# Expert combine in 12 groups of two tiles, weight rounding and row statistics in the stage before, output stored in six parts

## The chip, the cores and the metric

The kernel runs on one core of a Trainium2 chip as one program. TensorE (PE) multiplies, VectorE (DVE) and ScalarE (ACT) do elementwise work and read PSUM, GpSimd (POOL) does some elementwise work and issues the indirect DMAs, SyncE (SP) issues most other DMAs. Each engine runs its own list of instructions in order and waits on semaphores. The metric is device time in microseconds (us).

## The reference

The input is 4 sequences of 750 rows; inside, rows are 256 wide. Cut to what matters, the reference computes

```python
h = ewma(x) @ W.T + b                       # token mix
h = h + attention(layernorm(h))             # one head, rotary positions
u = layernorm(h)                            # first layer
hd = u + rmsnorm(causal_attention(u, 16 heads) @ wo)
dense = hd + rmsnorm(silu(hd @ w1) * (hd @ w3) @ w2)
p, e = top_k(softmax(u @ router_w), 2)      # 8 experts, 2 for a row
moe = rmsnorm(p[0] * expert[e[0]](u) + p[1] * expert[e[1]](u))
h = h + dense + moe
h = h + local_attention(layernorm(h))       # second layer: 16 heads, window 128
u = layernorm(h)
h = h + qlinear(gelu(qlinear(u, w1, b1)), w2, b2)

def qlinear(x, w, b):                       # integers by the greatest absolute value
    sx, sw = max(abs(x)) / 127, max(abs(w)) / 127
    return (round(x / sx) @ round(w / sw).T + b) * (sx * sw)
```

## The kernel before

The state `h` stays in SBUF as 24 tiles of 125 rows by 256. The program is a chain of blocks; the engines meet at the end of each.

- **a** `stage_tok_attn`: token mix and attention of one head.
- **b** `stage_heads(local=False)`: attention of 16 heads, router, and the rows written to `scratch_slots` in expert order.
- **c** `stage_ffn` / `ffn_program`: the dense FFN in 24 units (6 chunks of 4 tiles, 4 slices of the hidden width each). Units 0 to 7 come first, then 54 expert tiles of 128 rows, then units 8 to 23. An expert tile is loaded by SP (`x_rows`, 4 buffers), turned (`T1`, L1685), multiplied, and stored by SP (`out_rows`). SP's list is: load of tile j+4 (after `T1(j)`), store of tile j (after its copy `ocp`), and so on. In units 8 to 23 POOL gathers each row's two expert results back (48 indirect DMAs, L1867), and DVE, ACT and POOL weigh, normalise and add them in 6 groups of 4 tiles at the units in `MOE_AT`. POOL also raises to the power -1/2 for the rms norms (`root`, L1850; `moe_root`, L1854).
- A block `give_back`, in which POOL clears 53 semaphores one by one.
- **d** `stage_heads(local=True)`: local attention. Both calls of `stage_heads` begin with a block that loads weights (SP), splits them (DVE, L853 to L861), and then a block of steps in four batches, which `Trips` sets in order by due times. Step `norm` takes the row statistics (DVE), the power (POOL, L1173) and the normalised rows `u` (DVE, L1247). After its first power POOL fills the constant parts of `v_ext` and `k_st` (L1176 to L1180). Step `wo` adds the attention result to `h` (DVE, L1443).
- **e** `stage_quantised`: loads the two weight matrices, takes row statistics and `u` of all 24 tiles, the greatest absolute values of both weights and of `u`, rounds all three (scale and add a large constant on ACT, subtract it on DVE), turns them on PE, then per chunk of 500 rows 8 products with gelu (ACT) and the maxima of the result (DVE, L2239), then the second product. There ACT shifts a chunk (L2128), DVE makes the integers (L2250), PE multiplies, POOL adds the scaled `b2` to `h` (L2100) and DVE adds the product (L2259).
- A last block stores `h` in one DMA of 3 MB (L2307).

## Time and profile before

| what | us |
|---|---|
| median of three runs | 2019.85 (2017.98 to 2026.34) |
| profiled execution | 2026.32 |
| its span | 2024.5 |
| stage a ends, b begins | 282.67, 283.29 |
| c's first load | 929.81 |
| c's last addition, d's first load | 1407.31, 1411.78 |
| d ends, e begins | 1861.72, 1862.35 |
| e's last addition, store issued | 1996.67, 1997.16 |

Over the span PE is busy 73%, DVE 57%, ACT 35% and POOL 15%. Such shares mix stages; the rows below are read stage by stage. In a row of the timeline the bracket says how long the engine had been idle before it and for what it waited. In a row of groups, the idle time and its causes stand behind the second bar.

### The profile page before, as it was taken

How to read it: one execution, taken by the hardware profiler on the slowest of the kernel's cores; microseconds unless marked ns; L12 is line 12 of the kernel's file. 1: busy time of each engine (PE TensorE's matmuls, PEld its weight loads, DVE VectorE, ACT ScalarE, POOL GpSimd, SP SyncE). 2: the span in 40 equal slices, each digit the busy share in tenths (PEclk: the TensorE clock that was granted, in tenths of full speed). 3: DMA queues.
4: the chain of work that ended last, by engine and by line, in shares of the span. 5: the costliest groups of instructions: out<-in, count | busy, mean ns of one | idle time of the engine just before them, and what ended most of it. 6: DMA issues, size and time to landing. Idle time of an engine off the chain costs nothing. (4 is left out here: it accounts for less than half of the span.)

```text
span 2024.5 us, 32403 instructions
## 1 busy us (share of the span) xinstructions
PE 1484.2 (73%) x10894; PEld 1159.3 (57%) x10894; DVE 1161.9 (57%) x2480; ACT 703.6 (35%) x1409; POOL 311.4 (15%) x222
## 2 busy tenths in 40 slices
PE   3578855989789788883978779585258988997353
PEld 2577744566466465542866668474246867785223
DVE  3666545766756767733633332275655766665774
ACT  0122221444444444442533332242022333343491
POOL 0111104112021023000000005600402010100111
PEclk8788876889889789895989999798677999899777
DMA  2000005234142152107112223300154152411001
GB/s 88 0 1 1 0 27 155 60 109 107 32 144 74 32 163 74 32 1 235 58 65 77 70 71 82 95 1 23 62 138 138 48 144 59 136 36 46 0 0 61
DMA packets 100032, 139.01 MB, mean 69 GB/s; under 512 B 30171, under 2 KB 88929, under 8 KB 99745
## 3 DMA queue, kind: packets, MB, share of 16 engines
q1 hardware_dynamic: 86433, 122.92, 20.8%
q0 software_dynamic: 12672, 13.45, 2.5%
q8 instruction: 93, 1.52, 0.3%
q10 hardware_dynamic: 768, 0.58, 0.1%
q14 instruction: 66, 0.54, 0.1%
HBM read 74.96 MB, written 61.27 MB: 67 GB/s over the span
## 5 line engine op out<-in xcount | busy, mean ns | idle before, releaser
L1143 ACT ACTIVATE b_probs<-b_ps 125x500 f32<-125x500 f32 (+1 forms) x352 | 187.4, 568 | 154.0 <-PE b_ps L1019 137.7
L1393 DVE TENSOR_REDUCE b_neg<-b_ps 125x1 f32<-125x500 f32 (+3 forms) x304 | 183.7, 645 | 77.8 <-PE b_ps L985 67.1
L979 PE MATMUL b_ps<-b_k_st,b_q_st 96*125 96x500 bf16 (+3 forms) x512 | 151.3, 340 | 48.9 <-DMA b_k_st<-scratch_stacks 21.9
L1143 ACT ACTIVATE d_probs<-d_ps 125x504 f32<-125x504 f32 (+1 forms) x176 | 100.5, 589 | 164.4 <-PE d_ps L1019 161.4
L1015 PE MATMUL b_ps<-b_q_st,b_k_st 99*125 99x500 bf16 (+3 forms) x512 | 147.9, 341 | 12.5 <-ACT b_probs L1143 10.2
L1393 DVE TENSOR_REDUCE d_neg<-d_ps 125x2 f32<-125x504 f32 (+2 forms) x176 | 116.7, 679 | 57.8 <-PE d_ps L982 50.8
L979 PEld LDWEIGHTS b_ps<-b_k_st,b_q_st 96*125 96x125 bf16 x512 | 74.3, 150 | 89.9 <-DVE b_neg L1393 30.1
L167 PE MATMUL c_ps<-c_hd,c_dw_hi 128*128 128x500 f32 x192 | 78.6, 410 | 64.2 <-DVE c_ag L1904 34.1
L979 PE MATMUL d_ps<-d_k_st,d_q_st 96*125 96x252 bf16 (+2 forms) x384 | 97.9, 289 | 33.7 <-DMA d_k_st<-scratch_stacks 29.8
L1015 PE MATMUL d_ps<-d_q_st,d_k_st 99*125 99x252 bf16 (+2 forms) x384 | 92.8, 278 | 16.0 <-ACT d_probs L1143 7.3
L1015 PEld LDWEIGHTS b_ps<-b_q_st,b_k_st 99*125 99x125 bf16 x512 | 69.2, 147 | 56.3 <-ACT b_probs L1143 39.0
L1038 PE MATMUL b_ps<-b_probs,b_v_ext 125*32 125x238 f32 (+6 forms) x1408 | 100.5, 401 | 0.2
L982 PE MATMUL d_ps<-d_mask_q,identb 125*125 125x252 bf16 (+2 forms) x384 | 95.0, 281 | 0.0
L167 PE MATMUL c_ps<-c_ew_hi,c_g_hi 128*128 x216 | 81.5, 377 | 17.1 <-issue 12.3
L1867 POOL DMA_INDIRECT c_rows<-scratch_slot_out,slot x48 | 59.9, 1248 | 218.7 <-DMA scratch_slot_out<-c_obufs 204.4
L1019 PE MATMUL d_ps<-d_mask_k,identb 125*125 125x252 bf16 (+2 forms) x384 | 90.6, 272 | 0.0
L979 PEld LDWEIGHTS d_ps<-d_k_st,d_q_st 96*125 96x125 bf16 x384 | 55.8, 148 | 48.6 <-DMA d_k_st<-scratch_stacks 30.1
L1019 PE MATMUL b_ps<-b_mask_k,identb 125*125 125x125 bf16 x384 | 82.6, 232 | 0.0
L167 PEld LDWEIGHTS c_ps<-c_hd,c_dw_hi 128*128 128x128 f32 x192 | 38.1, 198 | 73.3 <-DVE c_dw_lo L1898 30.5
L985 PE MATMUL b_ps<-b_mask_q,identb 125*125 125x125 bf16 x384 | 77.9, 236 | 0.0
L168 PE MATMUL c_ps<-c_hd,c_dw_hi 128*128 128x500 f32 x192 | 77.7, 405 | 0.0
L169 PE MATMUL c_ps<-c_hd,c_dw_lo 128*128 128x500 f32 x192 | 77.4, 403 | 0.0
(371 smaller groups left out, 4073.1 us busy)
## 6 DMA issues: line engine op xcount, KB each, us to landing
scratch_stacks<-b_part SPq DMA_DIRECT2D x48, 375.0 KB, 4.7
scratch_stacks<-d_part SPq DMA_DIRECT2D x48, 375.0 KB, 4.4
b_q_st<-scratch_stacks SPq DMA_DIRECT2D x16, 562.5 KB, 5.1
b_k_st<-scratch_stacks SPq DMA_DIRECT2D x16, 562.5 KB, 6.8
d_q_st<-scratch_stacks SPq DMA_DIRECT2D x16, 562.5 KB, 4.9
d_k_st<-scratch_stacks SPq DMA_DIRECT2D x16, 562.5 KB, 6.5
c_xrows<-scratch_slots SPq DMA_DIRECT2D x54, 128.0 KB, 2.0
c_ew_raw<-in_L_ffn_ew_dram SPq DMA_DIRECT2D x24, 256.0 KB, 6.5
```

Of the source, the lines that this page charges most:

```text
L167: eng.matmul(out, lhs[0], rhs[0], start=first, stop=False)
L168: eng.matmul(out, lhs[0], rhs[1], start=False, stop=False)
L169: return eng.matmul(out, lhs[1], rhs[0], start=False, stop=last)
L979: mm = pe.matmul(out, q_st[0:STACK, hh, i * TT:(i + 1) * TT], k_st[0:STACK, hh, k0:k0 + n], start=True, stop=True)
L982: mm = pe.matmul(out, identb[:TT, :TT], mask_q[:, mc:mc + n], start=False, stop=True, skip_group_check=True)
L985: mm = pe.matmul(out[:, n - TT:n], identb[:TT, :TT], mask_q[:], start=False, stop=True, skip_group_check=True)
L1015: mm = pe.matmul(out, k_st[0:ROWS, hh, j * TT:(j + 1) * TT], q_st[0:ROWS, hh, q0:q0 + n], start=True, stop=True)
L1019: mm = pe.matmul(out[:, 0:w], identb[:TT, :TT], mask_k[:, 0:w], start=False, stop=True, skip_group_check=True)
L1038: mm = pe.matmul(ps[32 * e:32 * e + 32, 4 + bank, a0 - s0:a1 - s0], v_ext[:, j, g * HG + e, :], probs[:, (g * NT + j) % 2, e, a0 - q0:a1 - ...
L1143: act.activation(dst, second_out(x, unit), ACT.Exp).then_inc(c["exp"].sem, 1)
L1393: dve.tensor_reduce(dst, ps[:TT, bank, 0:per * n].rearrange("p (m n) -> p m n", n=n), AX_X, ALU.max, negate=True).then_inc(free_sem(t, p), 1)
L1867: pool.indirect_dma_start(rows[k][:, i], None, scratch["slot_out"], bass.IndirectOffsetOnAxis(ap=slot[:, k, i:i + 1], axis=0))\
```

## The change

- **c, loads**: six buffers of `x_rows` where there were four, so that SP asks for tile j+6 after `T1(j)`.
- **c, combine**: 12 groups of 2 tiles (`GT`), one in each of the units 10 to 21. POOL issues the gathers of groups 0 to 2 in unit 8 and those of one more group in each unit from 9 to 17. `moe_finish` scales both tiles before it adds them, without the chained waits.
- **c, start**: DVE waits for the small constants (`const_in`) in `finish(0)`, no more before its first work.
- **Blocks**: `give_back` is gone. Semaphores of a and c are cleared by POOL in the first block of the stage behind. The last block is gone, and blocks end without POOL's drain.
- **b and d, start**: the filling of `k_st` and `v_ext` moves to POOL in the first block, where weights load.
- **d**: in batch 0, eight steps load the transposed weights of e (the host now gives `w1` and `w2` transposed) in pieces of 512 KB on ACT's queue. DVE takes the absolute maxima, POOL the maximum over rows, ACT shifts four pieces, POOL subtracts the constant. After each `wo`, DVE takes the statistics, the maximum and the minimum of the tile's rows. A step `final` in each batch gathers mean and rstd.
- **e**: the greatest |u| follows from each row's extremes, mean and rstd. Chunks are normalised, rounded and turned two ahead of the products, and loops are written out. Maxima are taken over four slices at a time (L2238 after). `b2` enters as a product of 96 rows. The second product goes in halves of a chunk, and SP stores each chunk after its additions (6 DMAs of 500 KB).

```diff
+GATHERS = 12
+GT = NTILES // GATHERS
+GOT = 6
+GATHER_AT = {8: range(0, 3), **{n: range(n - 6, n - 5) for n in range(9, 18)}}
+MOE_AT = {n: n - 10 for n in range(10, 22)}
+XB = 6
...
             def x_rows(j):
-                if j >= 4:
-                    sp.wait_ge(s["t1"], j - 3)
-                sp.dma_start(xrow[j % 4], scratch["slots"][bass.ds(row_of(j), P)]).then_inc(x_in[j % 4], 16)
+                if j >= XB:
+                    sp.wait_ge(s["t1"], j - XB + 1)
+                sp.dma_start(xrow[j % XB], scratch["slots"][bass.ds(row_of(j), P)]).then_inc(x_in[j % XB], 16)
...
             for n in range(PRE_UNITS, UNITS):
-                if n < PRE_UNITS + GATHERS:
-                    g = n - PRE_UNITS
-                    for i in range(g * CT, (g + 1) * CT):
+                for g in GATHER_AT.get(n, ()):
+                    for i in range(g * GT, (g + 1) * GT):
...
             def finish(c):
                 dve.wait_ge(s["rms_ok"], c + 1)
+                if c == 0:
+                    dve.wait_ge(s["const_in"], 32)
...
-            dve.wait_ge(s["const_in"], 32)
             make(0)
...
+            @block.gpsimd
+            def _(pool):
+                pool.memset(k_st[STACK:ROWS], 1.0).then_inc(set_const, 1)
+                pool.wait_ge(set_const, 1)
+                pool.memset(v_ext[:, :, :, HD:2 * HD], 0.0).then_inc(set_const, 1)
...
+                for sem in used:
+                    pool.sem_clear(sem)
...
+        if local:
+            steps_of_batch += over(0.1, 3.9, [(name, (k,)) for k in range(8) for name in ("w8_in", "w8")])
+            steps_of_batch += [(GROUPS + ROWS_OUT_BY + 0.01, ("final", ()))]
...
+                elif kind == "w8_in" and isinstance(t, int) and t == 0 and which == 0:
+                    (k,) = args
+                    if k:
+                        act.wait_ge(q["w_used"], k)
...
+                        pool.wait_ge(q["w_shift"], k - 3)
+                        pool.tensor_scalar(q["wq"][:, (k - 4) // 2, k % 2 * PIECE:(k % 2 + 1) * PIECE], q["raw"][:], -ROUND,
+                                           None, ALU.add).then_inc(q["w_used"], 1)
...
                     dve.sem_inc(free_sem(t, p), 1)
+                    dve.bn_stats(q["stats"][:, i], h[:, tile, :]).then_inc(c["f_row"].sem, 1)
+                    for k, op in enumerate((ALU.max, ALU.min)):
+                        dve.tensor_reduce(q["ext_now"][:, k, i:i + 1], h[:, tile, :], AX_X, op).then_inc(c["f_row"].sem, 1)
...
+            rows = out.rearrange("b (i p) d -> p (b i) d", p=TT)
+            for c in range(NCH):
+                sp.wait_ge(s["added"], CT * (c + 1))
+                sp.dma_start(rows[:, c * CT:(c + 1) * CT], h[:, c * CT:(c + 1) * CT]).then_inc(s["stored"], 16)
...
+            for c in range(NCH):
+                if c + 2 < NCH:
+                    normalise(c + 2)
+                if c + 1 < NCH:
+                    turned(c + 1)
+                if c + 2 < NCH:
+                    integers(c + 2)
+                extremes(c)
...
+            hid_integers(0)
+            for c in range(NCH):
+                if c + 1 < NCH:
+                    hid_integers(c + 1)
+                add(c)
```

The first place is POOL's list in c's last phase, before: `c_rms` is the power of the dense FFN's norm, `c_rms_m` that of a combine group, and the DMAs are the gathers.

```order
L588 UNCONDITIONAL_BRANCH
L1846 UNCONDITIONAL_BRANCH
L1850 TENSOR_TENSOR c_rms<-c_rms,c_half 125x4 x2
L1867 DMA c_rows<-scratch_slot_out,slot 125x256 x48
L1850 TENSOR_TENSOR c_rms<-c_rms,c_half 125x4
L1854 TENSOR_TENSOR c_rms_m<-c_rms_m,c_half 125x4 x3
```

After the change the same place begins so:

```order
L583 UNCONDITIONAL_BRANCH
L1905 UNCONDITIONAL_BRANCH
L1909 TENSOR_TENSOR c_rms<-c_rms,c_half 125x4 x2
L1925 DMA c_rows<-scratch_slot_out,slot 125x256 x20
L1913 TENSOR_TENSOR c_rms_m<-c_rms_m,c_half 125x2
L1925 DMA c_rows<-scratch_slot_out,slot 125x256 x4
```

The 48 gathers that stood in one piece ahead of the third `c_rms` are now 20, then four ahead of each further `c_rms_m`.

The second place is POOL's list from the end of c to d's first steps, before (ISA x53 are the cleared semaphores, `d_rot` and `d_part` are rotary steps):

```order
L1850 TENSOR_TENSOR c_rms<-c_rms,c_half 125x4 x2
L1516 UNCONDITIONAL_BRANCH
L93 UNCONDITIONAL_BRANCH
L96 ISA x53
L92 UNCONDITIONAL_BRANCH
L1166 UNCONDITIONAL_BRANCH
L1173 TENSOR_TENSOR d_rstd<-d_rstd,d_half 125x6
L1176 MEMSET d_v_ext 125x96x16
L1178 MEMSET d_v_ext 125x96
L1180 MEMSET d_k_st 3x12000
```

And after the change:

```order
L1575 UNCONDITIONAL_BRANCH
L861 UNCONDITIONAL_BRANCH
L863 MEMSET d_k_st 3x12000
L865 MEMSET d_v_ext 125x96x16
L867 MEMSET d_v_ext 125x96
L869 ISA x55
L801 UNCONDITIONAL_BRANCH
L1185 UNCONDITIONAL_BRANCH
L1192 TENSOR_TENSOR d_rstd<-d_rstd,d_half 125x6
L1201 TENSOR_TENSOR d_rot<-d_prod 128x750
```

The three fills stand ahead of the clears and ahead of the first power, and the branches into a block of its own for the clears are gone.

The third place is DVE's list from d's last tiles into e, before (`d_o` is the attention result over its sum, `h` the state):

```order
L1433 RECIPROCAL d_rden<-d_ps 125x16
L1435 TENSOR_TENSOR d_o<-d_ps,d_rden 125x256
L1443 TENSOR_TENSOR h<-d_ps,h 125x256 x3
L588 UNCONDITIONAL_BRANCH
L2175 UNCONDITIONAL_BRANCH
L2195 BN_STATS e_stats<-h 125x6 x6
L2198 BN_AGGR e_mv<-e_stats 125x2 x6
```

After, from the last tile's addition on (`q_` tiles live through d and e, `e_far` are distances of a row's extremes from its mean in units of rstd):

```order
L1468 TENSOR_TENSOR h<-d_ps,h 125x256
L1472 BN_STATS q_stats<-h 125x6
L1474 TENSOR_REDUCE q_ext_now<-h 125x1 x2
L1478 MEMSET d_waiter 125x1
L1480 BN_AGGR q_mv_now<-q_stats 125x2 x6
L1482 TENSOR_SCALAR q_ve<-q_mv_now 125x6
L1483 COPY q_mv<-q_mv_now 125x12
L1484 COPY q_ext<-q_ext_now 125x2x6
L1486 COPY q_rstd<-q_ve 125x6
L583 UNCONDITIONAL_BRANCH
L2202 UNCONDITIONAL_BRANCH
L2242 TENSOR_TENSOR e_far<-q_ext,q_mv 125x24
```

Statistics stand behind each addition in d, and e no longer begins with those of 24 tiles.

## Rows read from the trace of the kernel before

**Rows 1.** Windows by stage: length, busy us (instructions) of each engine, clock, DMA

```profile
1034.00:1224.00 190.00, 151.65 (x825) 123.43 (x824) 62.66 (x153) 70.76 (x206) 0.00 (x0) 0.95 0.22 71
1224.00:1401.00 177.00, 140.77 (x775) 122.65 (x773) 89.07 (x194) 54.44 (x139) 69.01 (x57) 0.91 0.19 50
1672.00:1766.00 94.00, 83.95 (x742) 67.85 (x741) 61.36 (x131) 31.74 (x59) 13.38 (x7) 0.91 0.34 93
```

**Rows 2.** Timeline of c's start: start, us, engine, line, idle before it

```profile
934.69 1.57 ACT L1751 ACTIVATE c_dw_hi<-c_dw_raw 128x1024 fp32r<-128x1024 f32 x2 [9.91 <-DMA c_dw_raw<-in_L_ffn_w_dram]
...
946.75 2.96 DVE L1898 TENSOR_TENSOR c_dw_lo<-c_dw_raw,c_dw_hi 128x1024 fp32r<-128x1024 f32 x3 [21.44 <-DMA c_ff_w<-in_L_ffn_ff_norm_w_dram]
948.03 0.79 PE L167 MATMUL c_ps<-c_hd,c_dw_hi 128*128 128x500 f32 x1 [30.07 <-DVE c_dw_lo L1898]
```

**Rows 3.** Waits of PE in the expert tiles: total, times, longest

```profile
PE c_ps L1685 <- DMA c_xrows<-scratch_slots: 25.5, 25, 2.8
```

**Rows 4.** Timeline of PE there: first matmuls of two tiles in a row

```profile
1049.53 0.49 PE L167 MATMUL c_ps<-c_ew_hi,c_g_hi 128*128 x1 [0.47 <-issue]
...
1052.09 0.48 PE L167 MATMUL c_ps<-c_ew_hi,c_g_hi 128*128 x1
```

**Rows 5.** Waits of PE and DVE in c's last phase

```profile
PE c_ps L167 <- DVE c_ag L1904: 34.1, 7, 22.4
DVE c_ps L1920 <- POOL c_rms L1850: 27.1, 3, 24.8
```

**Rows 6.** Groups of POOL in c's last phase: busy, mean ns, idle before

```profile
L1867 POOL DMA_INDIRECT c_rows<-scratch_slot_out,slot x48 | 59.9, 1248 | 218.7 <-DMA scratch_slot_out<-c_obufs 204.4 <-issue 14.3
```

**Rows 7.** Timeline of d's first block: its first load

```profile
1411.78 1.44 SPq L814 DMA_DIRECT2D d_pv_sb<-in_L_attn_Wqkv_dram  x3
```

**Rows 8.** Timeline of d's start: weights split, first rows normalised, POOL's fill

```profile
1422.80 1.89 DVE L857 TENSOR_TENSOR d_w_lo<-d_o,d_w_hi 128x512 fp32r<-128x512 f32 x3
...
1429.23 12.93 DVE L1247 TENSOR_SCALAR d_u<-h,d_mv,d_rstd 125x256 f32<-125x256 f32 x6 [1.44 <-POOL d_rstd L1173]
1430.93 10.12 POOL L1180 MEMSET d_k_st<- 3x12000 bf16 x1
```

**Rows 9.** Groups of DVE in d: statistics of a tile

```profile
L1236 DVE BATCH_NORM_STATS2 d_stats<-h 125x6 f32 x12 | 4.1, 411 | 4.6 <-issue 4.6
```

**Rows 10.** Timeline of d's end, DVE

```profile
1861.30 0.42 DVE L1443 TENSOR_TENSOR h<-d_ps,h 125x256 f32<-125x256 f32 x1 [0.44 <-PE d_ps L1065]
```

**Rows 11.** Timeline of e up to the last maximum, DVE

```profile
1873.29 2.02 DVE L2202 TENSOR_SCALAR e_u<-h,e_mv,e_rstd 125x256 f32<-125x256 f32 x6 [1.39 <-POOL e_rstd L2088]
1875.35 1.75 DVE L2205 TENSOR_REDUCE e_peak_u<-e_u 125x6 f32<-125x1536 f32 x1
...
1912.65 0.68 DVE L2232 TENSOR_SCALAR e_u<-e_u 125x1024 f32<-125x1024 f32 x1
1913.25 2.45 DVE L2226 CAST e_uT<-e_ps 128x1000 bf16<-128x1000 f32 x2
...
1952.45 5.29 DVE L2239 TENSOR_REDUCE e_peak_h<-e_hid  x8 [1.40 <-ACT e_hid L2123]
```

**Rows 12.** Timeline of e's second product and store: ACT, POOL, DVE, SP's queue

```profile
1959.01 21.23 ACT L2128 ACTIVATE e_hid<-e_hid,e_inv  x6 [2.12 <-DVE e_inv L2191]
1965.21 17.57 POOL L2100 TENSOR_TENSOR h<-h,e_b2s 125x2048 f32<-125x2048 f32 x3 [6.79 <-issue]
1966.32 5.55 DVE L2250 TENSOR_SCALAR e_qh<-e_hid 128x4000 bf16 x1 [1.41 <-ACT e_hid L2128]
...
1986.38 2.23 DVE L2250 TENSOR_SCALAR e_qh<-e_hid 128x4000 bf16 x1
1988.53 1.65 DVE L2259 SCALAR_TENSOR_TENSOR h<-e_ps,e_out_scale,h 125x256 f32 x4
...
1997.16 0.29 SPq L2307 DMA_DIRECT2D out_dram<-h  x1
```

**Rows 13.** DMA issues: operation, count, KB each, median us to landing

```profile
c_hd<-scratch_hdT SPq DMA_DIRECT2D x12, 500.0 KB, 5.5
```

More of the change, by code:

```diff
@@ L1623, in _ @@
             sp.wait_ge(cleared, 16)
-            for j in range(4):
+            for j in range(XB):
                 x_rows(j)
@@ L2061, in stage_quantised @@
-        block = stack.enter_context(nc.Block())
+        mv, ext, rstd, scale, inv, top = (q[n] for n in ("mv", "ext", "rstd", "scale", "inv", "top"))
+        W1, W2, U, HID = range(4)
+        UPB, HALF_K = 6, FC // 2
+        names = ("loaded zeroed peaked topped scaled normed u_shift u_int u_turned u_ready biased up_mm gelu hid_peak "
+                 "rows_ok q_shift q_ready down_mm added linked stored").split()
+        s = {n: m.sem(f"e_{n}") for n in names}
+        block = stack.enter_context(nc.Block(no_gpsimd_drain=True))
@@ new lines, in _ @@
+            pe.wait_ge(s["gelu"], NCH * FC)
+            pe.wait_ge(s["rows_ok"], 1)
+            pe.wait_ge(s["zeroed"], 2)
+            for c in range(NCH):
+                for half in range(2):
+                    pe.wait_ge(s["q_ready"], 2 * c + half + 1)
+                    for i in range(CT):
+                        if c >= 2 and half == 0:
+                            pe.wait_ge(s["added"], (c - 2) * CT + i + 1)
+                        acc = ps[:TT, CT * (c % 2) + i, 0:D]
+                        if half == 0:
+                            pe.matmul(acc, ones[:], b2_rows[:], start=True, stop=False)
+                        for k in range(half * HALF_K, (half + 1) * HALF_K):
+                            mm = pe.matmul(acc, qh[:, c % 2, k, i * TT:(i + 1) * TT], w2T[:, k, :], start=False,
+                                           stop=k == FC - 1)
+                        if half == 1:
+                            mm.then_inc(s["down_mm"], 1)
@@ L2216, in _, with normalise @@
-            for k, w in ((W1, flat_hid[:, 0:FC * D]), (W2, flat_hid[:, FC * D:2 * FC * D])):
-                dve.wait_ge(w_shift, k + 1)
-                dve.tensor_scalar(w, w, -ROUND, None, ALU.add).then_inc(w_int, 1)
+                link(dve.reciprocal(inv[:, col], scale[:, col]))
+                dve.sem_inc(s["scaled"], 1)
+            def normalise(c):
+                for i in range(c * CT, (c + 1) * CT):
+                    dve.tensor_scalar(u[:, i], h[:, i, :], mv[:, i, 0:1], rstd[:, i:i + 1], ALU.subtract, ALU.mult)\
+                       .then_inc(s["normed"], 1)
@@ new lines, in integers, with turned, extremes @@
+            def integers(c):
+                dve.wait_ge(s["u_shift"], c + 1)
+                rows = u[:, c * CT:(c + 1) * CT, :]
+                dve.tensor_scalar(rows, rows, -ROUND, None, ALU.add).then_inc(s["u_int"], 1)
+            def turned(c):
+                dve.wait_ge(s["u_turned"], c + 1)
+                dve.tensor_copy(uT[:, :, c * CN:(c + 1) * CN], ps[:, UPB:UPB + KC, 0:CN]).then_inc(s["u_ready"], 1)
+            def extremes(c):
+                for half in range(2):
+                    k0, k1 = half * HALF_K, (half + 1) * HALF_K
+                    dve.wait_ge(s["gelu"], c * FC + k1)
+                    dve.tensor_reduce(peak_h[:, c, k0:k1], hid[:, k0:k1, c * CN:(c + 1) * CN], AX_X, ALU.max,
+                                      apply_absolute_value=True).then_inc(s["hid_peak"], 1)
@@ L2235, in _ @@
[L2235 to L2242 removed]
+            normalise(1)
@@ L2267, in _, with hid_integers @@
-            integers(NCH // 2 - 1, 1)
-            for par in range(2):
-                add(NCH // 2 - 1, par)
-            dve.wait_ge(added, ADDED_FIRST + NTILES)
+            def hid_integers(c):
+                for half in range(2):
+                    k0, k1 = half * HALF_K, (half + 1) * HALF_K
+                    dve.wait_ge(s["q_shift"], 2 * c + half + 1)
+                    if c >= 2:
+                        dve.wait_ge(s["down_mm"], CT * (c - 1))
+                    dve.tensor_scalar(qh[:, c % 2, k0:k1], hid[:, k0:k1, c * CN:(c + 1) * CN], -ROUND, None, ALU.add)\
+                       .then_inc(s["q_ready"], 1)
@@ L2279, in audio_tower @@
         ready = keep.sem("const_ready")
-        stored = keep.sem("stored")
-        with nc.Block() as block:
+        with nc.Block(no_gpsimd_drain=True) as block:
             @block.gpsimd
```

471 lines of the change are left out of this document (214 added, 257 removed).

## The prediction

> **What bounds the kernel now.** I read the windows by stage first, then for each stage the waits of the engine that works most, and then the timeline where a long wait ends. No engine bounds the whole: each stage has its own limit.
>
> In the expert tiles of c, PE works 151.65 of 190.00 us [rows 1]. The list of its waits gives 25.5 us, in 25 pieces, to the rows that SP loads [rows 3]. A tile without such a wait takes 1052.09 - 1049.53 = 2.56 us [rows 4], while 54 tiles in 190.00 us are 3.52 each [rows 1]. The late load thus costs more than its listed wait, since the pipeline behind it refills.
>
> In c's last phase PE works 140.77 of 177.00 us [rows 1]. It waits 34.1 us for DVE, 22.4 of them at once, and DVE in turn waits 24.8 us for POOL's `c_rms` [rows 5]. POOL issues gathers meanwhile, 48 in (59.9 + 14.3), or 1.55 us each [rows 6].
>
> At the start of c, the splitting of weights on DVE waits until 946.75 for `c_ff_w`, which it does not use, and PE starts at 948.03, while ACT's high part was made from 934.69 on [rows 2]. At the start of d, six normalisations take 12.93 us, beside POOL's 10.12 us fill of `k_st` [rows 8]. Six alike take 2.02 us in e, with no fill running [rows 11].
>
> In d itself PE works 83.95 of 94.00 us of a batch, DVE 61.36 [rows 1]: PE bounds it, DVE has some 33 us of room. In e the engines take turns: from d's last addition (1861.30 + 0.42) [rows 10] to the shift of the second product at 1959.01 [rows 12] lie 97.3 us. Then 37.7 us of second product follow to 1996.67, and the store issued at 1997.16 [rows 12] ends with the span at 2024.5: 27.3 us with nothing beside it.
>
> **The change, part by part.** All of it goes against the profiled execution, 2026.32 us. The median of the runs lies 6.5 below, less than my range's width, and I leave the sum as it is.
>
> - *Six row buffers.* A load goes out two tiles, some 5 us, earlier than it did, and the longest wait was 2.8 [rows 3], so the wait should go. What is late next is PE itself. I take 2.65 us a tile: 54 x (3.52 - 2.65) = **-46**. Bounds: 25.5 if only the listed waits go, 54 x 0.96 = 52 if every tile is the clean one.
> - *Combine.* The first power of a group now stands behind 20 gathers, 20 x 1.55 = 31 us, where `c_rms` stood behind 48, 74 us. PE's work is 140.77 / 16 = 8.8 us a unit; the first gather can go only when the expert results are stored, one unit in, so the power comes about 40 us into the phase. DVE asks for it at the end of the third unit, at 26 to 29: a stall of 10 or so instead of 22.4. Thereafter POOL has 4 x 1.55 = 6.2 us of gathers a unit and keeps up. The other 11.7 us of the wait came with groups of four tiles; now every unit has one of two, which I count as fitting in DVE's room except where the dense norm falls in the same unit; 10 us remain. 36.2 idle becomes 20: **-16** (bounds 5 and 30).
> - *Start of c.* DVE can begin when ACT has made its first part, 934.69 + 1.57 / 2, instead of 946.75, and PE 1.3 us later; the second slice's parts come later, so not all is kept: **-9.5** (7 to 10.5). The constants are then waited for in `finish(0)`, after 6 units, long landed.
> - *Clears.* From 1407.31 to d's first load at 1411.78 [rows 7] lie 4.47 us, two block changes of about 0.63 (table) among them. One change stays: **-3.8**. The 53 clears, about 3.2 us, now run in d's first block.
> - *Fills.* In b and d the six normalisations should fall from 12.93 to 2.02: 10.9 each. The first block of d lasted from 1411.78 to the end of the split, 1422.80 + 1.89 [rows 8], 12.9 us. Fill, two small ones and clears are about 10.1 + 1.7 + 3.3 = 15.1 on POOL, so this block grows by about 2.4; DVE's split may meet the fill's last part. I take 8.5 each: **-17** (10 to 21).
> - *Rounding and statistics out of e.* Start to first turned chunk I count 8 us: four tiny linked steps, a maximum, one normalise of four tiles (4/6 x 2.02 = 1.35), a shift, integers and turn. Then DVE has per chunk 1.35 + 0.68 + 2.45 / 2 [rows 11] and two maxima of 2000 columns. Eight of 500 take 5.29, or 0.66 each, one of 1536 takes 1.75, so 1.05 ns a column and 2.24 for 2000: together 7.75 us. Four such chunks, two shorter ones (5.7 and 4.5), 2.5 for the rows of `b2` and some 3 for the last gelus are 47; with the 8 and 1.3 for the last scale it is 56 instead of 97.3: **-40** (30 to 46).
> - *Second product.* ACT needs 21.23 / 6 = 3.54 a chunk. DVE needs 2.23 + 1.65 = 3.9, and 5.55 instead of 2.23 while POOL's add runs [rows 12]; the add is gone. PE gets 24 more products. I take 4.3 a chunk and 2.9 for the first half: 28.7 instead of 37.7: **-9** (0 to 13).
> - *Store.* Five of six parts go while later chunks are multiplied. After the last addition one part of 500 KB remains; loads of that size land after 5.5 [rows 13]; with issue and end I take 7 to 8 for 27.8: **-20**. A last block less is **-0.5**.
> - *Added work in d.* A tile gets statistics, 4.1 / 12 = 0.34 [rows 9], and two extremes of 256 columns, 0.41 each by the same slope: 1.16, or 28 us in 24 tiles; four finals of 2.5 and the weights' maxima (5.6) make it 43 on DVE. The cover is DVE's room beside PE. In a middle batch I count 3 of 9.5 exposed, +9 for three. Batch 0 has the weights too: +4, between 0 and 12. At the end nothing covers: DVE was idle 0.44 before the last addition [rows 10], and about six tiles' statistics with the last final follow: +8.5. **+21.5** (8 to 43).
>
> On batch 0: POOL subtracts the constant in four pieces of 1024 columns. One add of 2048 took 17.57 / 3 = 5.9 us [rows 12], so a piece costs up to 2.9. The normalisation of 12.93 against 2.02 shows that POOL's work can hold DVE for its whole length [rows 8, 11]. The Trainium skill (SBUF — State Buffer, Who interferes with whom) says that of a DVE instruction in a two-port mode and a GpSimd instruction the one that starts first keeps the shared pair for its whole length. By that rule each piece could hold DVE once, 4 x 2.9 = 12, and the sum would be 1894. That is the bound of 12 for batch 0. Against it stands that 13.38 us of POOL's rotary work in a batch leave PE at 83.95 of 94.00 [rows 1], so I keep 4.
>
> Sum: 2026.3 - 46 - 16 - 9.5 - 3.8 - 17 - 40 - 9 - 20 - 0.5 + 21.5 = **1886**.
>
> **The rivals.**
>
> *DVE becomes the bound in d.* If none of its 43 us is covered, the sum is 1886 + 21.5 = 1908. For it speaks that DVE's maxima are what PE's next scores wait for; against it, the 33 us of room in a batch [rows 1].
>
> *The combine only moves its queue, and the expert tiles keep their refills.* The gathers still stand ahead of the first power; if c's last phase gains nothing (+16) and the tiles win the listed 25.5 alone (+20), it is 1922. For it speaks that twice as many, smaller groups touch every unit; against it, the shorter queue of 31 us.
>
> *The parts of the store are slower than the whole.* If each needs its 5.5 us after the one before [rows 13], six take 33 us from the first chunk's end, about 7 into the second product: they end at 40, some 11 after the last addition, +4. With PE pacing the halves at today's 37.7 in all (+9) it is 1899. Beside this stands the Trainium skill (DMA: Bandwidth & Descriptors, Rules for kernel authors), which asks for at least 1 MiB a DMA. By that rule the split costs bandwidth. The trace agrees in sign: 3 MB in one piece took 27.3 us [rows 12], 4.6 for 500 KB against 5.5 for a transfer of 500 KB [rows 13].
>
> *The fills hold the split of weights instead.* Then the change does not do what it says at the starts of b and d: the 17 are lost, 1903.
>
> *Slower: PE's clock in d.* If DVE's extra steps break PE's runs, the granted clock could fall. All gains together are 162; d's four batches have about 4 x 84 = 336 us of PE work at 0.91 [rows 1]. This decides only when that work grows by 162, a factor 1.48, which is a mean clock of 0.61. Then about 2026, and below it slower; at 0.58 it is 2045. The windows shown stay above 0.9 in spite of their waits [rows 1].
>
> **How the numbers follow.** Forecast 0.60, with an own range of 1862 to 1908; DVE in d 0.13; combine 0.12; store 0.10; fills 0.03; clock 0.02. The low end lets the tiles, the combine and d come out half-way to their better bounds (3 + 7 + 7) and e at its own (11): 1858, rounded out to 1852. The high end takes in the combine rival at 1922 and a little: 1926. About 0.5%, or 10 us, is what a measurement of this kernel can tell from no change. Only the clock ends above that: faster 0.96, same 0.02, slower 0.02.
>
> **What would show it.** Tiles: no wait for `c_xrows`, 2.6 to 2.7 us from tile to tile. Combine: one wait for POOL of about 10 us in unit 10 and none above 6 later. Starts: PE's first product in c about 9 us after the first load of weights; six normalisations in about 2 us in b and d. d: batches of 97 us, not 105. e: the second product begins 56 us after the stage, chunks of 7.7. Store: span's end 6 to 8 us after the last addition. I am wrong if d grows by more than 43, if the tiles stay above 3 us, or if a stage a or b changes by more than the fills.

## The result and the profile after

The changed kernel takes 1912.43 us (median of four runs, 1908.81 to 1919.31) against 2023.09 of before beside it: a ratio of 0.9454 [0.9429, 0.9479]. Its profiled execution took 1908.81 us with a span of 1907.0, 117.5 less than before. The forecast of 1886 is 26 below the median, and 22.8 below the profiled execution (the sum started from the profiled execution of before). The outer range of 1852 to 1926 holds the result; the range of 1862 to 1908, given for the forecast itself, does not.

I set the marks of the stages side by side first, since that shows which terms to look at. These rows are of SP's queue after: the first loads of b, c and d, and the six stores.

```profile
288.91 0.40 SPq L812 DMA_DIRECT2D b_pv_sb<-in_L_ffn_wq_dram  x1
...
926.15 0.92 SPq L1648 DMA_DIRECT2D c_dw_raw<-in_L_ffn_w_dram  x2
...
1326.74 1.43 SPq L812 DMA_DIRECT2D d_pv_sb<-in_L_attn_Wqkv_dram  x3
...
1878.70 20.00 SPq L2123 DMA_DIRECT2D out_dram<-h  x6
```

And POOL's queue after, at the program's first pattern, at the first power of a combine group, at the fill and the first power of d, and at e's first maximum over rows.

```profile
8.30 0.28 POOL L2314 TENSOR_SCALAR_AFFINE_SELECT ident<-ident 128x128 f32<-128x128 f32 x1 [7.36 <-issue]
...
1196.00 0.74 POOL L1913 TENSOR_TENSOR c_rms_m<-c_rms_m,c_half 125x2 f32<-125x2 f32 x1
...
1326.74 10.09 POOL L863 MEMSET d_k_st<- 3x12000 bf16 x1 [3.56 <-POOLq L1575]
...
1345.34 1.32 POOL L1192 TENSOR_TENSOR d_rstd<-d_rstd,d_half 125x6 f32<-125x6 f32 x1 [6.69 <-DVE d_rstd L1267]
...
1802.39 0.10 POOL L2129 MEMSET e_peak_p<- 128x1 f32 x1 [0.58 <-POOLq L583]
...
1808.94 0.38 POOL L2133 PARTITION_ALL_REDUCE q_top<-e_peak_p  x1 [6.31 <-issue]
```

| stage | before | after | difference | forecast |
|---|---|---|---|---|
| a, to b's first load | 283.3 | 288.9 | +5.6 | 0 |
| b, to c's first load | 646.5 | 637.2 | -9.3 | -8.5 |
| c, to d's first load | 482.0 | 400.6 | -81.4 | -75.3 |
| d, to e | 450.6 | 475.7 | +25.1 | +13 |
| e, to the end | 162.2 | 104.6 | -57.6 | -69.5 |

Stages b and c are near the forecast, c with a gain that is 6 larger. Stage a, which the change hardly touches, became longer, and d and e each missed by 12.

**c.** PE's first product stands 8.68 us behind the first load (before 18.22), 9.5 less, and no wait for `c_xrows` is left. The rows are PE's timeline at the start, its instructions that read `c_xrows` (first and last start among them), and the waits of c's last phase.

```profile
934.83 0.76 PE L160 MATMUL c_ps<-c_hd,c_dw_hi 128*128 128x500 f32 x1 [20.53 <-DVE c_dw_lo L1949]
```

```profile
L1744 PE MATMUL c_ps<-ident,c_xrows x108: 272/273/299, 1007.3 to 1148.3; 128*128 128x128 f32 x108
its engine sat idle before it (us, times) until:
  DVE c_g_lo L2013: 0.8, 1
```

```profile
DVE c_rows L2002 <- POOL c_rms_m L1913: 20.6, 12, 11.4
PE c_ps L160 <- DVE c_ag L1955: 20.0, 4, 10.5
```

The 53 steps from 1007.3 to 1148.3 are 2.66 us each. From the first turned tile to unit 8 it is 148.1 us; before, the same stretch ran from 1021.0 to 1223.79, 202.8: a gain of 54.7. Not all of it is waiting that went away. The windows of before and of after over this stretch (columns as in [rows 1]) show that PE's own busy time fell from 159.42 us at a granted clock of 0.95 to 141.96 at 0.99:

```profile
1021.00:1223.79 202.79, 159.42 (x861) 129.33 (x859) 68.67 (x170) 75.04 (x221) 1.01 (x1) 0.95 0.21 67
```

```profile
1007.30:1155.41 148.11, 141.96 (x860) 123.79 (x859) 66.08 (x170) 72.25 (x221) 1.01 (x1) 0.99 0.28 90
```

In the last phase the stall of 22.4 in one piece [rows 5] became one of 10.5: DVE waits 11.4 for the power at 1196.00, which stands behind 20 gathers. The phase went from 177.2 to 164.4, with PE idle for 22.0 of it instead of 36.2.

**d.** The windows of after and of before run from power to power of `d_rstd` (L1192 after, L1173 before), the last one to e. They begin at the second power; the columns are those of [rows 1].

```profile
1411.96:1511.14 99.18, 84.32 (x757) 67.12 (x755) 65.29 (x126) 36.64 (x60) 25.20 (x13) 0.86 0.49 137
1511.14:1617.53 106.39, 91.64 (x829) 73.56 (x828) 72.95 (x166) 34.26 (x63) 14.81 (x9) 0.90 0.31 89
1617.53:1802.39 184.86, 161.33 (x1521) 126.90 (x1519) 123.82 (x298) 62.61 (x117) 17.38 (x10) 0.94 0.18 52
```

```profile
1504.30:1596.35 92.05, 80.96 (x759) 64.36 (x757) 60.33 (x119) 32.58 (x56) 13.38 (x7) 0.89 0.38 102
1596.35:1693.46 97.11, 86.83 (x830) 70.27 (x829) 66.34 (x137) 34.21 (x64) 13.38 (x8) 0.96 0.36 98
1693.46:1862.35 168.89, 157.82 (x1518) 125.12 (x1516) 103.85 (x211) 62.58 (x117) 13.38 (x7) 0.95 0.21 57
```

These three grew by 7.1, 9.3 and 16.0, in all 32.4. The first has the weights' pieces and no statistics, the other two have the statistics. The start of d gave 7.3 back: six normalisations take 2.03 us, not 12.93 [rows 8], and the fill lies under DVE's wait for loads. The rows are DVE's timeline there.

```profile
1335.71 3.77 DVE L851 TENSOR_SCALAR d_o<-d_pv_sb 128x256 f32<-128x256 f32 x6 [9.53 <-DMA d_sin<-in_sin_heads_dram]
...
1346.70 2.03 DVE L1272 TENSOR_SCALAR d_u<-h,d_mv,d_rstd 125x256 f32<-125x256 f32 x6 [1.44 <-POOL d_rstd L1192]
```

**e.** DVE's timeline after, from the stage's start to the last addition, and ACT's row of the second product:

```profile
1802.43 0.18 DVE L2242 TENSOR_TENSOR e_far<-q_ext,q_mv 125x24 f32<-125x24 f32 x1 [0.41 <-PEq L583]
...
1809.35 0.15 DVE L2216 TENSOR_SCALAR q_scale<-q_top 128x1 f32<-128x1 f32 x1 [4.55 <-POOL q_top L2133]
...
1814.05 1.20 DVE L2232 CAST e_uT<-e_ps 128x1000 bf16<-128x1000 f32 x1 [1.88 <-PE e_ps L2167]
...
1896.62 1.79 DVE L2291 SCALAR_TENSOR_TENSOR h<-e_ps,e_out_scale,h 125x256 f32<-125x256 f32 x4 [2.15 <-PE e_ps L2197]
```

```profile
1868.18 22.35 ACT L2157 ACTIVATE e_hid<-e_hid,q_inv 128x2000 f32<-128x2000 f32 x12 [3.43 <-DVEq L2218]
```

The second product begins 65.8 us after the stage where 56 were forecast. It ends 30.2 later, at 1896.62 + 1.79 = 1898.4, and the span ends 8.6 behind that, against 27.3 behind the store of before [rows 12].

### The profile page after: what moved, and what is told of

Read it like the earlier page. It is cut to its first block and busy times, and to the rows that moved or that the text cites. A ratio compares the mean times of both kernels' runs of the same rounds, so it can differ in the third digit from the quotient of the medians.

```text
span 1907.0 us, 32104 instructions
## 1 busy us (share of the span) xinstructions
PE 1471.0 (77%) x10886; PEld 1160.6 (61%) x10886; DVE 1140.2 (60%) x2529; ACT 692.1 (36%) x1404; POOL 309.2 (16%) x226
## 5 line engine op out<-in xcount | busy, mean ns | idle before, releaser
L984 PE MATMUL b_ps<-b_k_st,b_q_st 96*125 96x500 bf16 (+3 forms) x512 | 150.3, 338 | 46.8 <-DMA b_k_st<-scratch_stacks 20.5
L1020 PE MATMUL d_ps<-d_q_st,d_k_st 99*125 99x252 bf16 (+2 forms) x384 | 95.5, 284 | 24.6 <-DMA d_q_st<-d_negT 12.7
L160 PE MATMUL c_ps<-c_hd,c_dw_hi 128*128 128x500 f32 x192 | 78.6, 410 | 40.5 <-DVE c_dw_lo L1949 20.5
L987 PE MATMUL d_ps<-d_mask_q,identb 125*125 125x252 bf16 (+2 forms) x384 | 97.3, 286 | 0.0
L1020 PEld LDWEIGHTS d_ps<-d_q_st,d_k_st 99*125 99x125 bf16 x384 | 55.0, 145 | 37.2 <-ACT d_probs L1162 15.5
```

The source lines that it names most:

```text
L160: eng.matmul(out, lhs[0], rhs[0], start=first, stop=False)
L984: mm = pe.matmul(out, q_st[0:STACK, hh, i * TT:(i + 1) * TT], k_st[0:STACK, hh, k0:k0 + n], start=True, stop=True)
L987: mm = pe.matmul(out, identb[:TT, :TT], mask_q[:, mc:mc + n], start=False, stop=True, skip_group_check=True)
L1020: mm = pe.matmul(out, k_st[0:ROWS, hh, j * TT:(j + 1) * TT], q_st[0:ROWS, hh, q0:q0 + n], start=True, stop=True)
```

## The experiments

Totals are single runs unless rounds are named. Before took 2014 to 2020 us beside them.

**What makes POOL late at the first instruction: e1_lib_end and e2_drain.** Between max-over-rows instructions and others POOL's list has an instruction without operands, which the trace names. It takes 8 ns itself and stands ahead of the 6.31 us of idle time in e:

```profile
L2133 POOLq MODIFY_POOL_CONFIG  x2: 8/8/8, 1802.8 to 1802.9; - x2
```

The end of the list before, and of the changed kernel:

```
L2076 ISA e_top<-e_peak 128x1
L2100 ISA
L2100 TENSOR_TENSOR h<-h,e_b2s 125x2048 x3
L2017 UNCONDITIONAL_BRANCH
```

```
L2133 ISA
L2133 ISA q_top<-e_peak_p 128x1
L2133 ISA q_top<-e_peak_hid 128x1
L2083 UNCONDITIONAL_BRANCH
```

Before, the program went back to ordinary operations ahead of the add in e (6.79 idle there [rows 12]). The changed one ends on the maximum; my theory was that the next execution then begins with the change of code. e1_lib_end adds one small add behind it, e2_drain restores the drains at the ends of blocks.

```diff
+            pool.wait_ge(s["zeroed"], 3)
+            pool.tensor_tensor(home[:], home[:], home[:], ALU.add)
...
-        block = stack.enter_context(nc.Block(no_gpsimd_drain=True))
+        block = stack.enter_context(nc.Block())
```

> The changed kernel with one more addition of 128 numbers on POOL behind the last maximum over partitions. In the changed kernel POOL's first affine select waits 7.36 us for no other engine (0.50 before the change), and stage b begins at 288.9 instead of 283.3. Theory A: POOL needs a change of code between the maximum over partitions and its ordinary operations; the changed program ends behind such a maximum, so the next execution begins with the change back. Then here the affine select waits about 0.5 us, b begins near 282, the addition itself waits 6 to 7 us inside the second product where nobody waits for it, and the whole is about 7 us shorter. Theory B: the wait at the start comes from the blocks that end without POOL's drain. Then the start stays at 7 us and the time as it was.

> The changed kernel with POOL's drain at the end of every block, as it was before the change. Theory A (POOL's code has to be changed back at the start because the program ended with a maximum over partitions): the first affine select still waits about 7 us, the rest moves by under 2 us. Theory B (the missing drain causes the wait at the start): it waits 0.5 us and stage b begins near 283.

e1_lib_end: 1896.34 us (median of four, ratio to before 0.9395 [0.934, 0.945]); e2_drain: 1908.02. Rows of POOL's timeline of e1_lib_end, at the same first pattern and at the added instruction, then of e2_drain.

```profile
1.44 0.29 POOL L2318 TENSOR_SCALAR_AFFINE_SELECT ident<-ident 128x128 f32<-128x128 f32 x1 [0.50 <-POOL ident L2316]
...
1865.97 0.18 POOL L2137 TENSOR_TENSOR e_home<-e_home 128x1 f32<-128x1 f32 x1 [7.62 <-issue]
```

```profile
8.09 0.28 POOL L2314 TENSOR_SCALAR_AFFINE_SELECT ident<-ident 128x128 f32<-128x128 f32 x1 [7.15 <-issue]
```

One add of 128 numbers takes 6.9 us off the program's start, because the change of code (7.62) now lies beside the second product. The drains are not the cause: with them the wait at the start is still 7.15. Over all runs shown here the wait at the first pattern is 6.95 to 7.63 in the eight without the add and 0.49 or 0.50 in the five with it. Stage a as a whole takes 279.9 to 286.6 us in the five runs of this section that have the add, 286.0 to 293.7 in the eight that have not (the changed kernel among them): 282.9 against 289.0 in the mean. In e1_lib_end itself b begins at 286.6, where 282 was expected, and the median fell by 16 where about 7 was expected; in the profiled executions the spans differ by 9.3, most of it in b (3.7) and d (3.5), which the add does not touch. So the 6.9 at the first pattern are shown, that stage a as a whole becomes 6 shorter rests on the means, and the rest of the 16 is not explained. The Trainium skill (GPSIMD Engine Reference, Instruction dispatch) says that the first call to freshly loaded code costs about 6 us with no visible instruction. The idle time of 6.31 agrees; those of 7.36 and 7.62, ahead of ordinary operations, are more than a microsecond longer, and the run adds that the cost passes from one execution to the next.

**What the added work in d costs: e3_no_weights, e4_no_stats, e10_spread, e11_double.**

The first piece is e3_no_weights, the second e4_no_stats, which leaves out the step `final` too; e10_spread makes the instructions of the second piece single steps, placed by the third; e11_double adds the fourth.

```diff
-            steps_of_batch += over(0.1, 3.9, [(name, (k,)) for k in range(8) for name in ("w8_in", "w8")])
...
-                    dve.bn_stats(q["stats"][:, i], h[:, tile, :]).then_inc(c["f_row"].sem, 1)
-                    for k, op in enumerate((ALU.max, ALU.min)):
-                        dve.tensor_reduce(q["ext_now"][:, k, i:i + 1], h[:, tile, :], AX_X, op).then_inc(c["f_row"].sem, 1)
...
+            steps_of_batch += over(GROUPS + 0.5, GROUPS + 2.5, [("stat", (i, n)) for i in range(NT) for n in range(3)])
...
+                    for k, op in enumerate((ALU.max, ALU.min)):
+                        dve.tensor_reduce(q["again"][:, k, i:i + 1], h[:, tile, :], AX_X, op)
```

> The changed kernel without the loading and rounding of the last stage's weights in d: the weights are ones and their scales one, so the output is not the reference's. From the second to the third power of the row norm, batch 0 of d took 92.1 us before and 99.2 after the change. Theory A (the rounding of the weights and the row statistics both cost in batch 0): it falls to about 95, the three other batches stay as after the change (106.4 and 184.5 in sum). Theory B (row statistics alone make d longer): batch 0 stays near 99. If POOL's four pieces hold DVE, batch 0 falls below 94.

> The changed kernel without the row statistics and extremes in d: mean zero, rstd one and extremes one are filled in, so the output is not the reference's. Theory A (the statistics on DVE delay PE, break its runs and lower its clock): d's batch 1 falls from 106.4 to about 97 with the clock back from 0.90 to 0.96, the last two from 184.5 to about 169, batch 0 from 99.2 to about 95, in sum about 28 us less. Theory B (the longer d comes from somewhere else in the change, the loads of weights or the blocks): under 10 us less.

> The changed kernel with the row statistics of d as steps of their own: one DVE instruction at a time, spread over two groups instead of three in one piece behind each addition. The work is the same. After the change the third to the fourth power of d took 106.4 us and the rest of d 184.9, before 97.1 and 168.9, without statistics 97.8 and 165.8. Theory A (the piece of 1.1 us behind the addition stands before maxima that PE waits for): spread, most of it falls into DVE's waits: about 100 and 176. Theory B (DVE has no room to give, any microsecond on it lengthens d): as after the change, 105 and 184.

> The changed kernel with the two extremes of each tile taken twice in d, the second time into a tile that nobody reads: 0.73 us more on DVE for each of 24 tiles, 17.5 us in all. Theory A (what DVE gets in d lengthens d one for one, although it is idle a third of the time): the third to the fourth power of d goes from 106 to 110 or 111, the rest from 184.5 to about 197, the whole about 17 us longer. Theory B (DVE's waits cover additions, and the statistics cost by their first use): under 9 us in all.

The totals are 1898.18, 1876.66, 1906.93 and 1910.15. I compare windows of d, which the other stages can't shift. The first, from d's second power to the third, holds the weights' pieces and no statistics; the two behind it, to e, hold the statistics. The first window of e3_no_weights, and all three of e4_no_stats and of e11_double:

```profile
1411.54:1500.80 89.26, 79.75 (x759) 63.08 (x757) 60.33 (x119) 32.58 (x56) 13.34 (x7) 0.90 0.37 105
```

```profile
1413.39:1506.52 93.13, 78.00 (x757) 61.36 (x756) 64.72 (x126) 36.50 (x60) 25.20 (x14) 0.93 0.52 146
1506.52:1604.27 97.75, 87.82 (x829) 71.20 (x828) 66.24 (x137) 34.11 (x63) 13.43 (x8) 0.94 0.34 97
1604.27:1770.03 165.76, 155.91 (x1521) 124.74 (x1519) 103.96 (x211) 62.55 (x117) 13.37 (x8) 0.96 0.20 58
```

```profile
1409.17:1502.63 93.46, 77.89 (x757) 61.24 (x756) 64.61 (x126) 36.52 (x60) 25.20 (x13) 0.93 0.51 146
1502.63:1609.75 107.12, 89.42 (x829) 71.25 (x828) 77.07 (x178) 34.15 (x63) 14.80 (x8) 0.95 0.32 89
1609.75:1804.84 195.09, 164.04 (x1521) 129.50 (x1519) 135.28 (x334) 62.61 (x117) 17.39 (x11) 0.93 0.17 49
```

Seven runs have all of d's work as the change has it (the changed kernel and six runs of this section). Their two windows with the statistics take 289.3 to 291.3 us together, 290.1 in the mean. Their first window varies more, from 93.5 at a granted clock of 0.93 to 99.2 at 0.86 and 99.7 at 0.88, 97.2 in the mean.

*Weights.* Without them the first window takes 89.3, 8 less than that mean and 4 to 10 less than single runs. Their bounds were 0 to 12. It is also below the 94 that was to be the sign of POOL's pieces holding DVE, but the rows show no such hold as the fill's was: against e3_no_weights DVE's busy time in the changed kernel's window grows by 65.29 - 60.33 = 4.96, of which four maxima of the weights are 4.87, and no DVE instruction there takes over 1.8 us.

*Statistics.* Without them the two windows take 263.5, 26.6 less. Their DVE work is 1140.2 - 1114.1 = 26.1 us (busy time of the whole page with and without them), and DVE waits 5.2 more for the power in the four finals. So most of it came back as time, though DVE is idle for 33 us of the changed kernel's middle window. Spread, the same work takes 291.8: placing alone gains nothing. PE's busy time in the two windows is 253.0 with the statistics and 243.7 without, at a higher granted clock, so about a third of the cost lies in PE's own work and the rest in its waits.

*Extremes doubled.* This adds 1154.7 - 1140.2 = 14.5 us to DVE's busy time (not 17.5, since instructions that follow each other overlap) and 12.1 to the two windows: nothing clear in the middle one (107.1, against 105.0 to 107.0 in the seven runs), its full length in the last (195.1 against 182.5 to 184.9, for 11.5 more of DVE's work). That lies between the 17 and the 9 of the two theories. Why the middle window covers the second helping and not the first is open. So is a remainder: e4_no_stats takes 263.5 in the two windows where before takes 266.0.

**Where the lead ends: e12_ahead.** Each group of heads has its first steps at the time g - 1 - `AHEAD`, in units of a group; the change left `AHEAD` at the value of before. The run also has the edit of e6_e_start, below.

```diff
-        AHEAD, FIRSTS_BY, TURN_AT, MAX_IN_AT = (0.383, 0.673, 1.0, 1.148) if local else (0.219, 0.60, 0.783, 0.943)
+        AHEAD, FIRSTS_BY, TURN_AT, MAX_IN_AT = (0.45, 0.673, 1.0, 1.148) if local else (0.219, 0.60, 0.783, 0.943)
```

> The kernel of the run on the start of e, with the first products and maxima of a group of heads in d begun 0.45 of a group ahead instead of 0.383, so that DVE's row maxima are done earlier against the products that need them. In that run the third to the fourth power took 106.6 us and the rest of d 184.3; after the change PE waited 12.7 us for the small DMA of the negated maxima, before the change 5.3. Theory A (DVE's work stands in the chain maxima, turn, DMA, second product; more lead covers it): about 102 and 178, and the waits for that DMA under 6 us. Theory B (the banks of PSUM that are handed round tie DVE to PE at any lead): no change within 1.5 us, or longer.

It took 1879.78 us, 8 less than e6_e_start. One of PE's waits and DVE's longest of d in the changed kernel, and the first of them in e12_ahead:

```profile
PE d_ps L1020 <- DMA d_q_st<-d_negT: 12.7, 5, 4.4
...
DVE d_neg L1418 <- PE d_ps L987: 43.2, 64, 4.9
```

```profile
PE d_ps L1020 <- DMA d_q_st<-d_negT: 0.5, 2, 0.3
```

DVE waits for PE's scores (`d_neg`) and PE for DVE's turned maxima (`d_negT`): the two answer each other. PE's wait for the turned maxima is 12.7 in the changed kernel, 6.5 in e6_e_start, 0.2 without the statistics and 0.5 with the longer lead (2.9 in e14_best, below, which has that lead too). The two windows with the statistics, in e6_e_start and in e12_ahead:

```profile
1497.28:1603.91 106.63, 90.43 (x827) 71.77 (x826) 73.07 (x166) 34.15 (x63) 14.80 (x8) 0.93 0.31 89
1603.91:1788.23 184.32, 161.09 (x1522) 127.98 (x1521) 124.03 (x298) 62.60 (x117) 17.39 (x11) 0.94 0.18 52
```

```profile
1499.98:1602.38 102.40, 86.13 (x828) 69.99 (x827) 73.11 (x166) 33.88 (x63) 14.80 (x8) 0.97 0.32 93
1602.38:1781.13 178.75, 154.79 (x1518) 123.83 (x1516) 123.09 (x297) 62.31 (x117) 17.38 (x11) 0.97 0.19 54
```

They take 281.2 instead of 291.0, 8 below the least of the seven runs, and close to the 102 and 178 of theory A. But the time that PE is not busy in them stays the same, 40.2 against 39.4: other waits took the place of that for the turned maxima. What fell is PE's busy time, from 251.5 to 240.9, at a granted clock of 0.97 instead of 0.93 and 0.94. So the earlier start helps, and the chain of maxima, turn and DMA is no longer waited for; that PE waits less in all, as theory A has it, is not what the rows show. The statistics have not become free: 263.5 is still 18 lower.

**e's start: e6_e_start.** With e1_lib_end's add, the greatest |u| over the rows comes from a PE transpose, a DVE maximum and a product with ones, without POOL, and the rows of `b2` move ahead of the wait for ACT's shift.

```diff
+            pe.transpose(ps[:1, UPB, 0:P], peak_p[:], ident[:]).then_inc(s["across"], 1)
...
+            pe.matmul(ps[:, UPB + 1, 0:1], row[:], greatest[:], start=True, stop=True).then_inc(s["spread"], 1)
...
+                    dve.tensor_reduce(greatest[:], ps[:1, UPB, 0:P], AX_X, ALU.max).then_inc(s["most"], 1)
```

> The changed kernel with the extra POOL addition at the end, with the greatest |u| taken over the rows by a transpose on PE, a maximum on DVE and a product with ones that spreads it, instead of POOL's maximum over partitions, and with the seven steps for the rows of b2 ahead of the integers of the third chunk. After the change DVE waited 4.55 us for POOL's maximum, which itself waited 6.31 us for no other engine; from the stage's first row step (1802.43) to the first gelu (1817.70) lie 15.3 us, and to the last shift's start (1868.18) 65.8. Theory A (the change of POOL's code stands on the path at the start of e): about 5 us less to the first gelu, and with the b2 steps in a wait of DVE some 2 more to the shift: 58 to 60. Theory B (what follows waits anyway, for ACT and PE): 63 or more.

It took 1887.83 us. DVE's first step of e there, and the end of its maximum over rows, 3.2 us later (6.9 in the changed kernel):

```profile
1788.27 0.18 DVE L2261 TENSOR_TENSOR e_far<-q_ext,q_mv 125x24 f32<-125x24 f32 x1 [0.41 <-PEq L583]
...
1791.47 0.15 DVE L2235 TENSOR_SCALAR q_scale<-q_top 128x1 f32<-128x1 f32 x1
```

The second product begins 58.9 us after the stage instead of 65.8. POOL's change of code and the moved rows of `b2` are thus 6.9 of the 9.8 that the forecast missed here. The other 2.9 were not traced.

**Store and buffers: e7_store_whole, e8_four_bufs.**

```diff
-            for c in range(NCH):
-                sp.wait_ge(s["added"], CT * (c + 1))
-                sp.dma_start(rows[:, c * CT:(c + 1) * CT], h[:, c * CT:(c + 1) * CT]).then_inc(s["stored"], 16)
+            sp.wait_ge(s["added"], NTILES)
+            sp.dma_start(rows, h[:]).then_inc(s["stored"], 16)
...
-XB = 6
+XB = 4
```

> The changed kernel with the output stored in one DMA of 3 MB after the last addition. After the change 8.6 us lie between the last addition's end and the end of the span. If the six parts hide the store as the prediction says: 27 to 28 us here, the whole 19 to 20 longer. If the parts slow each other or the second product, the product gets shorter (30.2 us from the first shift to the last addition) and the whole grows by less than 15.

> The changed kernel with four buffers of x_rows instead of six. After the change the expert tiles take 148.1 us from the first turn to the first product of unit 8, before it 202.8. If the two more buffers are what saved it: about 200 here. If a part came from elsewhere in the change (the drained queue of POOL, an earlier start), clearly less, 160 to 190.

e7_store_whole took 1926.7 us. Its store is issued as follows, and the span ends at 1924.9, 27.4 later; the second product itself keeps its length (30.35). The split is worth 27.4 - 8.6 = 18.8. The whole is 17.9 longer than the profiled execution of the changed kernel and 14 longer than its median, where 19 to 20 was expected. The Trainium skill (DMA: Bandwidth & Descriptors, Rules for kernel authors) asks for 1 MiB or more a DMA for the greatest bandwidth; here six parts of 500 KB beat one of 3 MB, since five of them go beside work.

```profile
1897.48 0.30 SPq L2122 DMA_DIRECT2D out_dram<-h  x1
```

e8_four_bufs took 1954.38 us. Its instructions that read `c_xrows`:

```profile
L1744 PE MATMUL c_ps<-ident,c_xrows x108: 271/273/422, 1014.7 to 1199.8; 128*128 128x128 f32 x108
its engine sat idle before it (us, times) until:
  DMA c_xrows<-scratch_slots: 18.1, 24
```

From first to last it is 185.1 us against 141.0 with six buffers, so two buffers are worth 44, where the listed wait is 18.1. The window up to unit 8 and another of PE's waits in it say where the rest lies:

```profile
1014.70:1206.97 192.27, 155.45 (x860) 126.07 (x859) 68.53 (x170) 75.17 (x221) 1.01 (x1) 0.97 0.22 71
```

```profile
PE c_ps L160 <- issue: 13.1, 29, 0.6
```

Of the 44, 18.1 are the listed wait, 12.5 are short idle times ahead of the first product of a tile (0.6 with six buffers), and 13.5 are busy time of PE (155.45 at a granted clock of 0.97, 141.96 at 0.99). Up to unit 8 it is 192.3, a little above the 160 to 190 that were expected if a part of the gain came from elsewhere. Before took 202.8, 10.5 more with the same four buffers: mainly 7.4 more of the listed wait (25.5) and 4.0 more busy time of PE (159.42 at 0.95). Why the loads came later there I have not found.

**Gathers: e13_late.** One group of gathers in each unit from 8 to 19, on top of e6_e_start, so that 12 stand ahead of the first power and not 20.

```diff
-GATHER_AT = {8: range(0, 3), **{n: range(n - 6, n - 5) for n in range(9, 18)}}
+GATHER_AT = {n: range(n - 8, n - 7) for n in range(8, 20)}
```

> The kernel of the run on the start of e, with one group of the combine gathered in each of the units 8 to 19, instead of three in unit 8: 12 gathers stand ahead of the first power of a group, not 20. After the change the longest wait of PE in c's last phase was 10.5 us, for DVE, which waited for that power. Theory A (the gathers ahead of the power make that wait): the power comes 8 x 1.55 = 12 us earlier, the wait falls under 2 us, and the phase from 164.4 to about 155. Theory B (DVE's own work for the group makes it, or a group gathered later is not there in time): less than 4 us shorter.

It took 1887.27 us, but c fell to 390.1 us (402.1 in e6_e_start), and its last phase from 164.4 to 152.3. The first power of a group stands 29.7 us into the phase instead of 40.6. PE's longest wait for DVE is still 4.7, where under 2 was expected. Stages a, b and d were 3.9, 2.1 and 4.0 longer in this run, which hid the gain in the total.

**All together: e14_best**, with five rounds.

> The earlier start of e, the longer lead of d's first steps, and one group of gathers per unit, put together. Theory A (the gains lie in separate stages and add): c from its first load to d's first load about 390 us as with the late gathers alone (400.6 in the changed kernel), d's windows as with the longer lead, about 1870 us in all, ratio to before 0.924 to 0.930. Theory B (the clock or a wait behind takes a gain back): c stays at 396 or above, or d returns to its windows without the lead, and the total stays at 1877 or above.

1869.93 us (1868.32 to 1877.29), ratio to before 0.9289 [0.9263, 0.9314]. Its waits of c's last phase, PE and DVE:

```profile
PE c_ps L160 <- DVE c_ag L1955: 10.8, 3, 4.7
```

```profile
DVE c_rows L2002 <- POOL c_rms_m L1913: 10.0, 12, 0.8
```

c takes 389.6 us and d's two windows with the statistics 280.6. Against the changed kernel the span is 40.5 shorter: 5.8 in a, 1.2 in b, 11.0 in c, 14.7 in d and 7.8 in e. The gains lie in separate stages and add.

## Why the prediction came out as it did

| term | forecast | measured |
|---|---|---|
| row buffers, expert tiles | -46 | -54.7 |
| combine | -16 | -12.8 |
| start of c | -9.5 | -10.0 |
| clears | -3.8 | -3.9 |
| fills, b and d | -17 | -16.6 |
| e to the second product | -40 | -30.9 |
| second product | -9 | -7.4 |
| store and last block | -20.5 | -19.2 |
| added work in d | +21.5 | +32.4 |
| stage a | none | +5.6 |
| sum | -140.3 | -117.5 |

The start of c is measured here to the first turned tile. Before, that stood 91.2 us behind the first load, after the change 81.1.

- **Tiles.** The mechanism holds: the wait is gone, and a tile takes 2.66 where 2.65 was said. The size of before was too small. I divided a window of 190.00 us [rows 1] by 54, but it leaves out the first 13 us, from 1021.0 on; 53 steps in 193.8 are 3.66 each, and a gain of 1.00 for each of 54 is 54 of the 54.7. That lies above the forecast's own bound of 52. e8_four_bufs puts 44 of it down to the buffers. Of the 54.7, 17.5 are PE's own busy time, which the forecast took as given.
- **Combine.** The wait came where the forecast put it, 40 us into the phase, and in its size (11.4). The whole gained 3 less: PE's idle time is 22.0, not 20, and its work takes 142.4 instead of 141.0. e13_late shows that the queue ahead of the first power held about 12 us of c.
- **Starts, clears, fills, store** came as worked out. The store rival falls by e7_store_whole, the fills rival by the normalisations of 2.03, in d and likewise in b.
- **Added work in d** is the step that was mis-sized, in its cover. "The cover is DVE's room beside PE" failed: a middle batch was to expose 3 of 9.5, but without the statistics the middle window is 8.6 shorter, and the two windows 26.6, where I exposed 17.5 (9 and 8.5). DVE is idle for 33 us of that window, but DVE and PE wait for each other in turn, and PE's own work took longer as well. The weights took 7.1 where I took 4. The prediction's own sign, batches of 97 and not 105, came out at 106. The rival in which DVE is the bound has the cover nearly right: DVE's busy time grew by 31.5 over the three windows, not 43, and the windows grew by 32.4. The total lands near its 1908 partly by other terms.
- **e's start** missed POOL's change of code. The four "tiny linked steps" include a maximum over rows, which begins 6.51 us after the stage; the change of code also came back as +5.6 in stage a. The rows had shown it: POOL's add in e begins after 6.79 of idle that waits for nothing [rows 12], and I took it for part of an add that was to go.
- **Clock in d** does not decide, as its rival would have it: it is 0.86 to 0.94 in the three windows, far above 0.61. But it is a part of the cost. In the two windows with the statistics PE is busy for 253.0 us (at 0.90 and 0.94) against 244.7 before (at 0.96 and 0.95), 8.3 of the 25.3 by which they grew. The rival's price at 0.58 is wrong too: 336 x (0.91 / 0.58 - 1) is 191, which gives about 2056 by its own sum and not 2045.
- **Slips and luck.** 54 x (3.52 - 2.65) is 47 and 97.3 - 56 is 41.3, not 46 and 40; put right, the forecast is about 1884. The result stays within the outer range with the help of the 8.7 that the tiles gave beyond their term, partly from busy time of PE that the forecast had not worked out.

## What to carry to other kernels

Idle time of an engine is cover only if nothing downstream waits for its next instruction: where two engines answer each other, count added work in full until a run without it says otherwise, then try an earlier start of the chain. Read the busy time of the waiting engine beside its waits: here both changed, in the tiles and in d. When an instruction that POOL needs other code for becomes the last of a program, or stands where an engine waits, price a change of code there, and put a cheap ordinary operation behind it where other engines are busy. To price a wait for a load, compare the time from tile to tile with and without it, over the whole loop; the listed wait was 18.1 of a loss of 44.

## What the runs showed of the hardware

A change of code on POOL took 6.0 to 6.3 us of idle ahead of a maximum over rows and 6.8 to 7.6 ahead of the next ordinary operation, and one left undone at the end of a program was paid at the start of the next execution (first pattern at 1.43 us before, 8.30 after, 1.44 with one add behind the maximum). A store of 3 MB in rows of 1 KB ended 27.4 us after its issue; six stores of 500 KB, five of them beside the second product, left 8.6. With the waits of the expert tiles gone, the granted clock there rose from 0.95 to 0.99 and PE's busy time for the same products fell from 159.4 to 142.0.
